# An accurate softplus built from five ScalarE calls, one more row on VectorE, and a looped group-norm statistic in a Mamba, patch-mixing and attention kernel

## The chip, the cores and the metric

The kernel runs on one core of a Trainium2 chip. The metric is the device time of one execution in microseconds (us). The "profiled execution" is one execution of the same program taken by the hardware profiler. The engines are called PE (TensorE), DVE (VectorE), ACT (ScalarE), POOL (GpSimd) and SP (SyncE, which only issues transfers here).

## The reference, cut to what matters

The input is x of shape (4, 128, 64, 64). The network has four blocks: two Mamba layers (each on a group-normed x, with a residual), one patch-mixing block with a big two-layer product, and one multi-scale self-attention. The change touches the two Mamba layers and the group norms of the other two blocks. Each Mamba layer computes, with 128 inner channels and 16 states:

```
xz = seq @ W_in.T;  u, z = split(xz)
u = silu(conv(u))
x_dbl = u @ W_x.T
dt = softplus(x_dbl[..., :R] @ W_dt.T + b_dt)
Bmat, Cmat = the next 16, the last 16 columns of x_dbl
h = exp(dt_t * A) * h + (dt_t * u_t) * B_t      # for every t
y = sum over the 16 states of h * C_t
y = (y + u * Dp) * silu(z);  out = y @ W_out.T
```

## The kernel before, in words

Both Mamba layers run in one stage, as 64 chunks (32 a layer) of 8 sequences. A chunk's working tile is 128 channels by 1024 tokens (8 sequences of 128 steps). A chunk has 16 units, one for each state s. The engines' programs are written out by hand, unit by unit, and joined by semaphores only:

- DVE, `dve_unit`: for most states it forms the drive, `dtu * B`, in PSUM (`dve_drive`, L781, "the drive" below), then the scan over time (`dve_scan`, L795). At unit 2 it also gates the previous chunk (`dve_gate`, L801).
- POOL, `pool_unit`: the product of state s-1 with its row of C (`pool_product`, L822), then its share of the preparation, then, two units ahead, the drive for the states in `POOL_UNITS` (`pool_drive`, L816). POOL also forms `dtu = dt * u` (L809, at unit 13). For the states in `POOL_UNITS` DVE only scans ("a POOL unit" below; "a DVE unit" has both drive and scan).
- PE, `pe_unit`: broadcasts the row of B for a DVE unit into one of two PSUM buffers `b_ps` (`pe_rows`, L681, which waits for the scan two units back), sums the product of the state three units back into `y_ps` (`pe_sum`, L693), then a piece of the preparation.
- ACT, `act_unit`: `decay = exp(dt * A)` for every unit (L771). For a POOL unit the decay goes into `b_ps` behind a small clearing (L767), and so it waits for the scan two units back; the other decays have four buffers.
- SP: one 512 KB broadcast of a C row for every unit, and one of a B row for each POOL unit; at unit 8 the write of the next chunk's B and C rows from `c_out` to DRAM (L612).

While chunk c is scanned, chunk c+1 is prepared piece by piece, all through one PSUM tile `prep_ps`: transposes and normalising (k=0 and 1), the convolution (k=1 and 2), silu (k=3), the B/C product (k=5), ACT's copies of it into `bc` and `c_out` (k=6, L730 and L732), a rest product (k=6) and its copy (k=7, L736), the dt product on PE (k=7, L665), softplus on ACT (k=8, L741), the z product on PE (k=10, L670) and silu of it (k=11). `k` is the unit of chunk c at which each engine does its part, behind its unit's own work. ACT also computes the next layer's norm statistics in small pieces at eight of the units (6 and 7 among them) of chunks 9 to 40 (L252, L242). Chunk 0 is prepared by itself ahead of the first unit, while DVE does the statistics of images 1 to 3 (`vector_stats`, L218) at the places k = 4, 10 and 13.

The group norms of the later blocks (class `GroupNorm`, method `vector`) begin with 128 BATCH_NORM_STATS instructions (L102), written out one by one. There are two such norms.

Of the kernel before, what the change touches and what calls it, by code (L numbers as in the profile page):

```python
# [27 lines left out]
def wait(eng, sem, value):  # L28

    if isinstance(value, int) and value <= 0:  # L30
        return
    eng.wait_ge(sem, value)
# [45 lines left out]
class GroupNorm:  # L78
# [14 lines left out]
    def vector(self, dve):  # L93
        nc, stats, mean_ps = self.nc, self.stats, self.mean_ps
        pair_sum, diff, square, spread = self.pair_sum, self.diff, self.square, self.spread
        dev, var, root = self.dev, self.var, self.root
        Xv = self.X[:, :].rearrange("p (b n f) -> p b n f", b=B, n=N)
        count_half = N
        for g in range(G):
            for b in range(self.first, B):  # L100
                at = (g + (b - self.first) * G) * 6
                nc.vector.bn_stats(out=stats[:, at:at + 6], in_=Xv[:, b, :, 2 * g:2 * g + 2]).then_inc(self.s_stats, 1)  # L102
        dve.wait_ge(self.s_stats, self.cols)
        steps = [0]

        def step(ins):
            steps[0] += 1
            ins.then_inc(self.s_chain, 1)
            dve.wait_ge(self.s_chain, steps[0])

        st = stats.rearrange("p (g k) -> p g k", k=6)
        nc.vector.tensor_tensor(diff, st[:, :, 1], st[:, :, 4], ALU.subtract)
        nc.vector.tensor_tensor(spread, st[:, :, 2], st[:, :, 5], ALU.add)
        step(nc.vector.tensor_tensor(pair_sum, st[:, :, 1], st[:, :, 4], ALU.add))
        step(nc.vector.tensor_tensor(square, diff, diff, ALU.mult))
        step(nc.vector.scalar_tensor_tensor(spread, square, count_half / 2.0, spread, ALU.mult, ALU.add))
        dve.wait_ge(self.s_mean, 1)
        step(nc.vector.scalar_tensor_tensor(dev, pair_sum, float(P), mean_ps[:, 0:self.cols], ALU.mult, ALU.subtract))
        step(nc.vector.tensor_tensor(square, dev, dev, ALU.mult))
        step(nc.vector.scalar_tensor_tensor(spread, square, 2.0 * count_half / (2.0 * P) ** 2, spread, ALU.mult, ALU.add))  # L120

        dve.wait_ge(self.s_var, 1)
        step(nc.vector.tensor_scalar(var, self.var_ps[:, 0:self.cols], 1.0 / (P * 2 * N), 1e-5,
                                     ALU.mult, ALU.add))

        dve.wait_ge(self.s_root, 1)
        step(nc.vector.reciprocal(root, root))

        step(nc.vector.tensor_tensor(square, root, root, ALU.mult))
        step(nc.vector.tensor_tensor(square, square, var, ALU.mult))  # L130
        step(nc.vector.tensor_scalar(square, square, -0.5, 1.5, ALU.mult, ALU.add))
        step(nc.vector.tensor_tensor(self.scale_g, root, square, ALU.mult))
        step(nc.vector.scalar_tensor_tensor(self.bias_g, mean_ps[:, 0:self.cols], -0.5 / P, self.scale_g,
                                            ALU.mult, ALU.mult))
# [369 lines left out]
C_AT = 2 * BLOCK  # L504
GATE_AT, OUT_AT, ADD_AT = 2, 14, 15
C_WRITE_AT = 8
POOL_UNITS = (2, 4, 6, 8, 10)
DVE_UNITS = tuple(s for s in range(S) if s not in POOL_UNITS)
B_ROWS, DRIVE_AHEAD, B_LOAD_AHEAD = 5, 2, 2


NORM_AT = [None] + [5 * (j - 1) for j in range(1, B)] + [PER_IMAGE * (j - B + 2) + 1 for j in range(B, 2 * B)]
# [18 lines left out]
def mamba_layers(nc, sem, tag, X, C, Ms, norm, s_x):  # L531
# [3 lines left out]
    with Memory(nc, tag) as m:  # L535
# [27 lines left out]
        s_lo = sem(f"{tag}_bc_low")  # L563
        s_cw = sem(f"{tag}_c_written")
        s_pdt = sem(f"{tag}_dt_matmul")
        s_dt = sem(f"{tag}_dt_ready")
        s_dtu = sem(f"{tag}_dtu_ready")
        s_pz = sem(f"{tag}_z_product")
# [16 lines left out]
        def weights(c):  # L585
            return Ms[c // CHUNKS]
# [41 lines left out]
        def pe_prep(pe, n, par, k):  # L628
# [36 lines left out]
                    last = nc.tensor.matmul(prep_ps[:, half(h)], weights(n)["w_dt"][:, :], u[:, par, half(h)], start=True, stop=True)  # L665
                last.then_inc(s_pdt, 1)
            if k == 10:
                wait(pe, s_dt, n + 1)
                for h in range(2):
                    nc.tensor.matmul(prep_ps[:, half(h)], weights(n)["w_z"][rows(h), :], xt[rows(h), :],  # L670
                                     start=True, stop=True).then_inc(s_pz, 1)
# [39 lines left out]
        def act_prep(act, n, par, k):  # L711
# [15 lines left out]
            if k == 6:  # L727
                wait(act, s_pbc, n + 1)
                wait(act, s_b, len(DVE_UNITS) * (n - 1))
                nc.scalar.activation(bc[:, par, :], prep_ps[:, :], ACT.Copy).then_inc(s_hi, 1)  # L730
                wait(act, s_cw, 16 * n)
                nc.scalar.activation(c_out[C_AT:C_AT + BLOCK, :], prep_ps[C_AT:C_AT + BLOCK, :],  # L732
                                     ACT.Copy).then_inc(s_cc, 1)
            if k == 7:
# [2 lines left out]
            if k == 8:  # L737
                wait(act, s_pdt, n + 1)
                wait(act, s_dtu, n - 1)
                wait(act, s_decay, S * (n - 1))  # L740
                nc.scalar.activation(dt[:, par, :], prep_ps[:, :], ACT.Softplus,  # L741
                                     bias=weights(n)["b_dt"][:, 0:1]).then_inc(s_dt, 1)
                act.preload_act_table_set(EXP_LN_TABLES)

            if k == 11:
                wait(act, s_pz, 2 * n + 2)
# [25 lines left out]
                                 scale=weights(c)["A"][:, s:s + 1]).then_inc(s_decay, 1)  # L772


        def dve_drive(dve, c, par, s):
            if s in POOL_UNITS:
                return
            if s == 0:
                wait(dve, s_dtu, c + 1)
            wait(dve, s_b, by_dve(c, s))  # L780
            nc.vector.tensor_tensor(b_ps[s % PAIRS][:, :], dtu[:, par, :], b_ps[s % PAIRS][:, :],  # L781
                                    ALU.mult).then_inc(s_drive, 1)
# [1464 lines left out]
```

## Time and profile before

| what | value |
|---|---|
| median of 3 runs | 5639.12 us (5637.48 to 5644.81) |
| the profiled execution's own time | 5637.48 us |
| its span, first to last instruction | 5635.7 us |
| Mamba stage within the span | about 52 to 3446 us, 64 chunks |
| patch-mixing block | about 3451 to 3887 us |
| last norm and attention | about 3888 us to the end |
| busy share: PE, DVE, ACT, POOL | 89%, 80%, 61%, 80% |

The span is 1.8 us shorter than the time of the same execution. A busy share is an average over stages with different limits. What a change in the Mamba stage costs has to be read from that stage.

### The profile page before, as it was taken

Reading aid. Unit: us, or ns where it says so; the run is one execution under the profiler, and the core shown is the slowest. Engines: PE = TensorE matmul, PEld = TensorE weight load, DVE = VectorE, ACT = ScalarE, POOL = GpSimd, SP = SyncE. Lnnn points to the kernel's source line nnn. Section 1 sums busy time; section 2 is a strip of 40 time slices with the busy share of each in tenths; the row PEclk is TensorE's granted clock in tenths of the full one; section 3 lists DMA queues with packets and bytes.
Section 4 is the critical chain, followed back from the end, with each engine's and each line's share of the span. In section 5 each row is a group of like instructions: output and inputs, shape, how many; then the busy total and the mean of one; then the engine's idle time right before and its main releaser. Section 6 shows DMA issues by size and latency. Waiting matters only on the chain. (4 is left out here: it accounts for less than half of the span.)

```text
span 5635.7 us, 68281 instructions
## 1 busy us (share of the span) xinstructions
PE 5006.5 (89%) x22742; PEld 2621.1 (47%) x22742; DVE 4530.2 (80%) x6402; ACT 3450.4 (61%) x4188; POOL 4494.9 (80%) x2067
## 2 busy tenths in 40 slices
PE   6999999999999999999999997982779999899898
PEld 3444444444444444444444444530446666566565
DVE  8999999999999999999999997005767677677665
ACT  5666676676676676666566562000667777677676
POOL 6999999999999999999999995001557777677676
PEclk9999999999999999999999999795889999999999
DMA  5656666566566555565566562592789999999999
GB/s 206 211 211 212 210 211 213 209 211 215 208 211 214 208 212 214 208 212 213 209 212 214 209 212 97 216 407 50 165 156 191 195 194 192 193 193 190 189 192 184
DMA packets 1416309, 1137.13 MB, mean 202 GB/s; under 512 B 1212666, under 2 KB 1222546, under 8 KB 1408532
## 3 DMA queue, kind: packets, MB, share of 16 engines
q1 hardware_dynamic: 1411480, 1131.52, 72.2%
q8 instruction: 182, 2.98, 0.2%
q10 hardware_dynamic: 4478, 1.25, 0.2%
q14 instruction: 169, 1.38, 0.1%
HBM read 814.23 MB, written 21.09 MB: 148 GB/s over the span
## 5 line engine op out<-in xcount | busy, mean ns | idle before, releaser
L822 POOL TENSOR_TENSOR mamba_state<-mamba_state,mamba_c_row 128x1024 f32<-128x1024 f32 x1024 | 2404.9, 2366 | 107.3 <-DVE mamba_state L795 96.8
L693 PE MATMUL mamba_y_ps<-mamba_state,ident 128*128 128x512 f32 x4096 | 1954.4, 602 | 146.9 <-POOL mamba_state L822 145.6
L795 DVE TENSOR_TENSOR_SCAN mamba_state<-mamba_decay,mamba_b_ps 128x1024 f32<-128x1024 f32 x704 | 1609.9, 2287 | 96.3 <-DVE mamba_b_ps L781 1.9
L1957 POOL TENSOR_TENSOR l3s_el<-l3s_s_sb,l3s_eh 128x1024 f16<-128x1024 f32 x512 | 1083.3, 2135 | 473.3 <-ACT l3s_s_sb L1942 454.3
L693 PEld LDWEIGHTS mamba_y_ps<-mamba_state,ident 128*128 128x128 f32 x4096 | 744.2, 189 | 995.6 <-issue 659.2
L1965 DVE TENSOR_SCALAR_CACHE_REDUCE l3s_s_sb<-l3s_s_ps 128x512 f32<-128x512 f32 x1024 | 705.3, 690 | 453.2 <-PE l3s_s_ps L1898 447.8
L1912 PE MATMUL l3s_o_ps<-l3s_vt,l3s_et 128*128 128x257 f16 x4096 | 806.0, 275 | 132.0 <-DMA l3s_et<-l3s_el 90.9
L781 DVE TENSOR_TENSOR mamba_b_ps<-mamba_dtu,mamba_b_ps 128x1024 f32<-128x1024 f32 x704 | 849.4, 1207 | 0.6 <-PE mamba_b_ps L681 0.6
L1941 ACT ACTIVATE l3s_eh<-l3s_s_sb,l3s_shift 128x1024 f16<-128x1024 f32 x512 | 583.5, 1140 | 429.3 <-DVE l3s_shift L1976 405.7
L795 DVE TENSOR_TENSOR_SCAN mamba_state<-mamba_b_ps,mamba_b_row 128x1024 f32<-128x1024 f32 x320 | 729.1, 2278 | 103.4 <-POOL mamba_b_row L816 103.3
L771 ACT ACTIVATE mamba_decay<-mamba_dt,mamba_A 128x1016 f32<-128x1016 f32 x704 | 782.9, 1133 | 12.5 <-DVE mamba_state L795 9.4
L816 POOL TENSOR_TENSOR mamba_b_row<-mamba_b_row,mamba_dtu 128x1024 f32<-128x1024 f32 x320 | 754.2, 2357 | 1.4 <-DMA mamba_b_row<-mamba_c_rows 1.4
L1914 PE MATMUL l3s_o_ps<-l3s_vt,l3s_et 128*128 128x129 f16 x4096 | 730.0, 221 | 0.0
L681 PE MATMUL mamba_b_ps<-mamba_bc,mamba_pick 128*128 128x512 f32 x1408 | 567.4, 484 | 71.4 <-DVE mamba_state L795 70.2
L1942 ACT ACTIVATE l3s_s_sb<-l3s_s_sb,l3s_shift 128x1024 f32<-128x1024 f32 x512 | 581.5, 1136 | 0.0
L1912 PEld LDWEIGHTS l3s_o_ps<-l3s_vt,l3s_et 128*128 128x128 f16 x4096 | 403.0, 98 | 339.9 <-issue 186.9
L1914 PEld LDWEIGHTS l3s_o_ps<-l3s_vt,l3s_et 128*128 128x128 f16 x4096 | 403.1, 98 | 104.7 <-issue 2.5
L681 PEld LDWEIGHTS mamba_b_ps<-mamba_bc,mamba_pick 128*128 128x128 f32 x1408 | 232.3, 189 | 426.3 <-issue 215.0
L1896 PE MATMUL l3s_s_ps<-l3s_xh 128*128 128x512 f16 x1024 | 391.5, 382 | 26.6 <-DVE l3s_xl L1867 25.8
L1897 PE MATMUL l3s_s_ps<-l3s_xl,l3s_xh 128*128 128x512 f16 x1024 | 390.9, 382 | 0.0
L1898 PE MATMUL l3s_s_ps<-l3s_xh,l3s_xl 128*128 128x512 f16 x1024 | 390.9, 382 | 0.0
L771 ACT ACTIVATE mamba_b_ps<-mamba_dt,mamba_A 128x1016 f32<-128x1016 f32 x320 | 349.5, 1092 | 0.0
(325 smaller groups left out, 5153.7 us busy)
## 6 DMA issues: line engine op xcount, KB each, us to landing
mamba_c_row<-mamba_c_rows SPq DMA_DIRECT2D x1024, 512.0 KB, 3.8
mamba_b_row<-mamba_c_rows SPq DMA_DIRECT2D x320, 512.0 KB, 4.8
l_ring_a<-in_L_conv_W SPq DMA_DIRECT2D x28, 1024.0 KB, 11.0
l2b_ring_b<-in_L_conv_W SPq DMA_DIRECT2D x26, 1024.0 KB, 11.1
l_ring_a<-in_L_conv_W SPq DMA_DIRECT2D x14, 704.0 KB, 12.7
l2b_ring_b<-in_L_conv_W SPq DMA_DIRECT2D x13, 704.0 KB, 12.7
l_ring_a<-in_L_conv_W SPq DMA_DIRECT2D x14, 640.0 KB, 12.1
l2b_ring_b<-in_L_conv_W SPq DMA_DIRECT2D x13, 640.0 KB, 12.1
```

The lines of the kernel that those rows point to most:

```text
L681: last = nc.tensor.matmul(b_ps[s % PAIRS][:, half(h)], C["pick"][:, DVE_UNITS.index(s) * P:(DVE_UNITS.index(s) + 1) * P], bc[:, par, half( ...
L693: last = nc.tensor.matmul(y_ps[:, half(h)], C["ident"][:, :], state[:, s % STATES, half(h)], start=False, stop=(s == S - 1))
L771: nc.scalar.activation(seq(to), seq(dt[:, par, :]), ACT.Exp, scale=weights(c)["A"][:, s:s + 1]).then_inc(s_decay, 1)
L781: nc.vector.tensor_tensor(b_ps[s % PAIRS][:, :], dtu[:, par, :], b_ps[s % PAIRS][:, :], ALU.mult).then_inc(s_drive, 1)
L795: nc.vector.tensor_tensor_scan(state[:, s % STATES, :], by, add, 0.0, ALU.mult, ALU.add).then_inc(s_scan, 1)
L816: nc.gpsimd.tensor_tensor(row, row, dtu[:, par, :], ALU.mult).then_inc(s_bdrive, 1)
L822: nc.gpsimd.tensor_tensor(state[:, s % STATES, :], state[:, s % STATES, :], c_row[:, s % C_ROWS, :], ALU.mult).then_inc(s_hc, 1)
L1912: high = lambda stop: nc.tensor.matmul(o_ps[par][:, 0:2 * P + 1], et[:, 0, slot, j, :], vt[:, mt, 0:2 * P + 1], start=(mt == 0), stop=stop)
L1914: lows = lambda: nc.tensor.matmul(o_ps[par][:, P:2 * P + 1], et[:, 1, slot, j, :], vt[:, mt, P:2 * P + 1], start=False, stop=False)
L1941: nc.scalar.activation(eh[:, part, off:off + EXPW], src, ACT.Exp, bias=shift[:, par:par + 1]).then_inc(s_eh, 1)
L1957: nc.gpsimd.tensor_tensor(el[:, part, off:off + EXPW], s_sb[:, par, j * EXPW:(j + 1) * EXPW], eh[:, part, off:off + EXPW], ALU.subtract).t ...
L1965: nc.vector.tensor_scalar(s_sb[:, par, kb * W:(kb + 1) * W], s_ps[(par * NB + kb) % SLOTS][:, 0:W], 0.0, None, ALU.add, ALU.max, accum_out ...
```

## The change

It does four things. (1) Softplus, one ScalarE call, becomes `relu(v) + log1p(exp(-|v|))`, where log1p is `ln(1+e) - (((1+e) - 1) - e)`: five ScalarE calls at k=8 and 9, one VectorE call at k=10 ("lost"), and two GpSimd subtract/add calls at k=11 and 12. The two table loads around Softplus have no call in the code that asks for them any more. (2) `POOL_UNITS` goes from five states (2, 4, 6, 8, 10) to four (2, 4, 7, 9), so DVE drives 12 states and not 11. (3) Two waits move: the z product on PE waits for Ln and "lost", and ACT at k=9 waits until the write of `c_out` has landed, since the new tile `gu` is the same memory. (4) The 128 statistics instructions of `GroupNorm.vector` become a hardware loop of 8 turns with 16 instructions each, whose addresses come from the loop's register.

```diff
-        for g in range(G):
-            for b in range(self.first, B):
-                at = (g + (b - self.first) * G) * 6
-                nc.vector.bn_stats(out=stats[:, at:at + 6], in_=Xv[:, b, :, 2 * g:2 * g + 2]).then_inc(self.s_stats, 1)
+        with dve.Fori(0, G // 4) as g:
+            for e in range(4):
+                for b in range(self.first, B):
+                    nc.vector.bn_stats(out=stats[:, bass.ds(g * 24 + (e + (b - self.first) * G) * 6, 6)],
+                                       in_=Xv[:, b, :, bass.ds(g * 8 + e * 2, 2)]).then_inc(self.s_stats, 1)
...
-POOL_UNITS = (2, 4, 6, 8, 10)
+POOL_UNITS = (2, 4, 7, 9)
...
-B_ROWS, DRIVE_AHEAD, B_LOAD_AHEAD = 5, 2, 2
+B_ROWS, DRIVE_AHEAD, B_LOAD_AHEAD = 4, 2, 2
...
-        c_out = m.sb("c_out", [P, TOK])
+        gu = m.sb("gu", [P, TOK])
+        c_out = gu
+        ln_e = m.sb("ln_e", [P, TOK])
...
             if k == 10:
-                wait(pe, s_dt, n + 1)
+                wait(pe, s_ln, n + 1)
+                wait(pe, s_lost, n + 1)
...
-                wait(act, s_cw, 16 * n)
+                wait(act, s_log1p, n)
...
-                nc.scalar.activation(dt[:, par, :], prep_ps[:, :], ACT.Softplus,
-                                     bias=weights(n)["b_dt"][:, 0:1]).then_inc(s_dt, 1)
-                act.preload_act_table_set(EXP_LN_TABLES)
+                nc.scalar.activation(dt[:, par, :], prep_ps[:, :], ACT.Relu, bias=weights(n)["b_dt"][:, 0:1]).then_inc(s_pos, 1)
+                wait(act, s_pos, n + 1)
+                nc.scalar.activation(prep_ps[:, :], prep_ps[:, :], ACT.Abs, bias=weights(n)["b_dt"][:, 0:1]).then_inc(s_abs, 1)
+                wait(act, s_abs, 2 * n + 1)
+                nc.scalar.activation(prep_ps[:, :], prep_ps[:, :], ACT.Exp, scale=-1.0).then_inc(s_abs, 1)
+            if k == 9:
+                wait(act, s_abs, 2 * n + 2)
+                nc.scalar.activation(ln_e[:, :], prep_ps[:, :], ACT.Ln, bias=1.0).then_inc(s_ln, 1)
+                wait(act, s_cw, 16 * (n + 1))
+                nc.scalar.activation(gu[:, :], prep_ps[:, :], ACT.Identity, bias=1.0).then_inc(s_one, 1)
...
+        def dve_prep(dve, n, par, k):
+            if k == 10:
+                wait(dve, s_one, n + 1)
+                nc.vector.scalar_tensor_tensor(gu[:, :], gu[:, :], -1.0, prep_ps[:, :],
+                                               ALU.add, ALU.subtract).then_inc(s_lost, 1)
...
         def pool_prep(pool, n, par, k):
+            if k == 11:
+                wait(pool, s_ln, n + 1)
+                wait(pool, s_lost, n + 1)
+                nc.gpsimd.tensor_tensor(ln_e[:, :], ln_e[:, :], gu[:, :], ALU.subtract).then_inc(s_log1p, 1)
+            if k == 12:
+                wait(pool, s_log1p, n + 1)
+                wait(pool, s_pos, n + 1)
+                nc.gpsimd.tensor_tensor(dt[:, par, :], ln_e[:, :], dt[:, par, :], ALU.add).then_inc(s_dt, 1)
...
+            if prep:
+                dve_prep(dve, c + 1, 1 - par, s)
             dve_scan(dve, c, par, s)
...
                         norm.vector_stats(dve, SECOND_STATS[k])
+                    dve_prep(dve, 0, 0, k)
```

In `dve_unit`, "lost" stands between the drive and the scan of unit 10. In the preparation of chunk 0 it stands behind the statistics of image 2 and ahead of those of image 3.

## Rows read from the trace of the kernel before

**Rows 1.** Busy time by stage; columns stand in the first line.
```profile
core 0: us, PE busy (x) PEld busy (x) DVE busy (x) ACT busy (x) POOL busy (x), PEclk, DMA share, GB/s
1000.00:2000.00 1000.00, 928.39 (x2694) 421.59 (x2694) 940.81 (x530) 683.77 (x1008) 970.72 (x435) 1.00 0.60 211
```

**Rows 2.** DVE in order of time, one chunk: start us, us, engine line.
```profile
2008.17 2.29 DVE L795 TENSOR_TENSOR_SCAN mamba_state<-mamba_decay,mamba_b_ps 128x1024 f32<-128x1024 f32 x1
2010.38 1.21 DVE L781 TENSOR_TENSOR mamba_b_ps<-mamba_dtu,mamba_b_ps 128x1024 f32<-128x1024 f32 x1
...
2013.92 1.21 DVE L781 TENSOR_TENSOR mamba_b_ps<-mamba_dtu,mamba_b_ps 128x1024 f32<-128x1024 f32 x1
...
2017.46 1.19 DVE L801 TENSOR_TENSOR mamba_yz<-mamba_sz,mamba_y_ps 128x1024 f32<-128x1024 f32 x1
2018.58 2.28 DVE L795 TENSOR_TENSOR_SCAN mamba_state<-mamba_b_ps,mamba_b_row 128x1024 f32<-128x1024 f32 x1
2020.77 1.21 DVE L781 TENSOR_TENSOR mamba_b_ps<-mamba_dtu,mamba_b_ps 128x1024 f32<-128x1024 f32 x1
...
2030.04 2.27 DVE L795 TENSOR_TENSOR_SCAN mamba_state<-mamba_b_ps,mamba_b_row 128x1024 f32<-128x1024 f32 x1
...
2043.27 2.29 DVE L795 TENSOR_TENSOR_SCAN mamba_state<-mamba_b_ps,mamba_b_row 128x1024 f32<-128x1024 f32 x1 [1.12 <-POOL mamba_b_row L816]
...
2060.99 2.29 DVE L795 TENSOR_TENSOR_SCAN mamba_state<-mamba_decay,mamba_b_ps 128x1024 f32<-128x1024 f32 x1
```

**Rows 3.** POOL in order of time, the same chunk.
```profile
2010.54 2.36 POOL L822 TENSOR_TENSOR mamba_state<-mamba_state,mamba_c_row 128x1024 f32<-128x1024 f32 x1 [1.18 <-DVE mamba_state L795]
...
2022.26 4.67 POOL L822 TENSOR_TENSOR mamba_state<-mamba_state,mamba_c_row 128x1024 f32<-128x1024 f32 x2
...
2040.77 2.37 POOL L816 TENSOR_TENSOR mamba_b_row<-mamba_b_row,mamba_dtu 128x1024 f32<-128x1024 f32 x1
```

**Rows 4.** PE in order of time, the same chunk.
```profile
2011.08 1.88 PE L693 MATMUL mamba_y_ps<-mamba_state,ident 128*128 128x512 f32 x4
...
2025.03 1.88 PE L693 MATMUL mamba_y_ps<-mamba_state,ident 128*128 128x512 f32 x4
2026.74 1.88 PE L653 MATMUL mamba_prep_ps<-mamba_u,mamba_w_bc 128*128 128x512 f32 x4
...
2033.60 1.88 PE L665 MATMUL mamba_prep_ps<-mamba_u,mamba_w_dt 128*128 128x512 f32 x4
...
2042.79 1.13 PE L670 MATMUL mamba_prep_ps<-mamba_xt,mamba_w_z 64*128 64x512 f32 x4
```

**Rows 5.** ACT in order of time, the same chunk.
```profile
2028.66 1.02 ACT L730 ACTIVATE mamba_bc<-mamba_prep_ps 128x1024 fp32r<-128x1024 f32 x1 [0.41 <-PE mamba_prep_ps L653]
2029.71 1.01 ACT L732 ACTIVATE mamba_c_out<-mamba_prep_ps 32x1024 f32<-32x1024 f32 x1
2030.74 1.15 ACT L771 ACTIVATE mamba_decay<-mamba_dt,mamba_A 128x1016 f32<-128x1016 f32 x1
2031.80 0.39 ACT L252 ACTIVATE mamba_norm_shared<-X,mamba_norm_minus 128x128 f32<-128x128 f32 x1
...
2032.30 1.01 ACT L736 ACTIVATE mamba_bc<-mamba_prep_ps 32x1024 fp32r<-32x1024 f32 x1
2033.22 0.15 ACT L767 ACTIVATE mamba_b_ps<-mamba_zero 128x8 f32<-128x8 f32 x1
...
2034.43 1.28 ACT L741 ACT_TABLE_LOAD   x1
2035.72 1.11 ACT L741 ACTIVATE mamba_dt<-mamba_prep_ps,mamba_b_dt 128x1024 f32<-128x1024 f32 x1
```

**Rows 6.** DVE at the stage's start and in the two later norms.
```profile
45.23 6.26 DVE L218 BATCH_NORM_STATS2 mamba_norm_shared<-X 128x6 f32<-128x128 f32 x32
...
52.45 1.22 DVE L781 TENSOR_TENSOR mamba_b_ps<-mamba_dtu,mamba_b_ps 128x1024 f32<-128x1024 f32 x1
...
3887.85 24.82 DVE L102 BATCH_NORM_STATS2 l3v_stats<-X 128x6 f32<-128x128 f32 x128 [0.32 <-PEq L1334]
...
3919.82 1.22 DVE L1507 SCALAR_TENSOR_TENSOR l3p_pool<-l3p_pool,scale_g 128x1024 f32<-128x1024 f32 x1
```

More of the change, by code:

```diff
@@ L565, in mamba_layers @@
         s_pdt = sem(f"{tag}_dt_matmul")
+        s_pos = sem(f"{tag}_dt_relu")
+        s_abs = sem(f"{tag}_dt_abs_exp")
+        s_ln = sem(f"{tag}_ln_ready")
+        s_one = sem(f"{tag}_one_plus_e")
+        s_lost = sem(f"{tag}_lost_ready")
+        s_log1p = sem(f"{tag}_log1p_ready")
         s_dt = sem(f"{tag}_dt_ready")
```

## The prediction

> **What bounds the kernel now.** I read the table by stage first. In the Mamba stage no engine is full: in 1000 us POOL is busy 971, DVE 941, PE 928, ACT 684 [rows 1]. Two nearly full engines that hand work to each other are bound by a ring of waits, so I read both in order of time over one chunk. The last scan of a chunk starts at 2008.17 and that of the next at 2060.99: a chunk takes 52.82 us [rows 2].
>
> The ring before. POOL waits 1.18 us for that last scan and starts at 2010.54; it then works without a pause (two of its products stand in one row at 2022.26) to the end of the drive for state 10, at 2040.77 + 2.37 = 2043.14 [rows 3]. These are 14 operations, (2040.77 - 2010.54) / 13 = 2.32 us each from start to start. The scan of state 10 has waited 1.12 us for that drive and starts at 2043.27; from there DVE needs 17.72 us to the start of scan 15 and 2.29 for it, which ends at 2063.28 [rows 2], and POOL goes on. 32.6 + 0.1 + 20.0 + 0.1 = 52.8: this is the period. DVE has about 1.6 us idle a chunk, POOL 1.6 to 1.8.
>
> **The change, part by part.**
>
> *DVE's own sum.* A DVE unit takes 3.54 us start to start (2010.38 to 2013.92), a POOL unit 2.19 (2018.58 to 2020.77), the gate 1.12 (2017.46 to 2018.58) [rows 2]. "Lost" is an elementwise call on 1024 columns with one PSUM input; the nearest rows are L781 at 1.21 and a SCALAR_TENSOR_TENSOR at 1.22 us [rows 2, 6]; I take 1.2. After: 12 x 3.54 + 4 x 2.19 + 1.12 + 1.2 = 53.6. Before it was 51.0. So DVE alone forbids a chunk under 53.6, 0.8 more than today's period.
>
> *POOL's own sum.* Before 16 products + 5 drives + dtu = 22; after 16 + 4 + 1 + 2 = 23, x 2.32 = 53.4. Nearly the same again.
>
> *PE.* One more pair of B-row products a chunk, about 0.6 us. PE had 52.82 x 0.072 = 3.8 us free. The pairs up to unit 6 stay five, so the crowded first half hardly moves. Nothing of its own; its place in the ring counts below.
>
> *ACT and the chain of the preparation.* Here the ring closes anew, because scan 9 is now a POOL unit. Its decay is behind the new calls in ACT's order, and nothing ran ahead. I follow it from ACT's start on `bc`, 2028.66 [rows 5], with today's times up to there:
> - copies of `bc` and `c_out`: 2030.74;
> - unit 7 is a POOL unit now, so clearing and exp, 1.21 (2033.22 to 2034.43): 31.95. Its scan 5 was done at 2030.04 + 0.1 (the next DVE start) [rows 2];
> - a piece of statistics 0.50, the low copy 1.02: 33.5;
> - the dt product, 1.88 [rows 4]: 35.4. Today's Softplus starts at 2035.72;
> - Relu, Abs, Exp. Softplus took 1.11 on this tile [rows 5]; each waits for the one before to end, 0.05 more: 38.9;
> - clearing and exp for unit 9, 1.21: 40.1.
> DVE without a wait would want scan 9 at 39.3: from 2010.38, six DVE units, three POOL units and the gate, 21.24 + 6.57 + 1.12 us [rows 2]. So it stalls about 0.8 us here. From scan 9 to the end of scan 10: 2.19 + 3.54 + 1.2 + 0.1 = 7.05. Ln and Identity on ACT end at 42.2, ahead of "lost" at 43.7: hidden by drive 10; bare they would cost up to 1.5 us. The write of `c_out` is issued right after its copy and should have landed long before 41.
>
> *The ring after.* Product 10 on POOL starts when scan 10 ends. Product 10, the subtract, product 11, the add, product 12, dtu, 13, 14 are 8 operations; 15, drive 2, 0, 1, drive 4, 2 are 6 more: 14 x 2.32 = 32.5. Then PE sums state 2 and makes the B/C product, 2025.03 to 2028.66 = 3.63 [rows 4, 5]. Then 40.1 - 28.66 = 11.45 on the chain above, then 7.05 on DVE, and 0.15 for crossings. Together 54.8 us. PE's own variant, where it is busy without a pause from 2011.08 to 2028.66 [rows 4], gives the same: 18.6 + 17.6 + 11.45 + 7.05 + 0.1 = 54.8. DVE's ring with the stall gives 53.6 + 0.8 = 54.4. In chunks without statistics pieces at units 6 and 7 the chain is 0.4 shorter (PE, not ACT, is then last): 54.4. So 32 chunks cost 2.0 us more, 31 cost 1.6, and the last, with nothing to prepare, about 1: +115 us. The bounds: nothing but DVE's sum, 0.8 x 64 = +51; and each new ACT call 0.2 dearer than I think with PE held up as long again, +1.2 a chunk over my value, +190.
>
> *The two table loads* of 1.28 us [rows 5] go. One of them lies in today's wait for the dt product, so the new chain starts only 0.3 us earlier than Softplus did; the second pays for one of the two added calls. Whether Relu and Abs need a load of their own no row shows: this trace has Copy, Identity and Exp without a load between them, Relu and Abs nowhere. The bounds are 0 and 2 x 1.28 a chunk; I take 0, nearest to Copy and Identity. The Trainium skill ("ScalarE: Activation LUTs", Table sets: the hidden batching unit) says that cheap functions such as relu and abs are in every set; by it the loads are zero, without it rival C below would deserve more.
>
> *The start of the stage.* Chunk 0 is prepared in the open. Today image 3's statistics run on DVE from 45.23 and drive 0 starts at 52.45, 7.22 us later [rows 6]. Now "lost" is queued ahead of them. The dt product is done near 47.5, so Relu to Identity (5 x 1.16) end near 53.3, "lost" at 54.5, and only then image 3's statistics: drive 0 at 61.7. POOL's subtract, add and dtu end beside it, 54.5 + 3 x 2.35 = 61.6. Scan 0 waited 1.1 us more for its decay, and now doesn't. +8 us. Without the queueing it would be about the same, by POOL.
>
> *The looped statistics.* 128 instructions take 24.8 us, 0.194 each, twice [rows 6]. In a loop each has two addresses to be computed in the sequencer. If that is under 0.194 us it is hidden by the engine's work; the trace has no register work. The bounds: 0; and as much again as half an instruction each, +12.4 per norm, +25. DVE's smallest calls here follow each other by about 0.1 us, so three such steps would be 0.25 to 0.3, of which part overlaps. I take +5 per norm, +10. The first norm has some 2 us of cover from score products on PE; the second has none. The Trainium skill ("Runtime: NRT & Kernel Launch", Instruction fetch mechanics) warns that a taken branch out of the two-page window costs a fetch. With a body of 16 calls and their address steps the branch target should still be in it; if it is not, 2 x 7 fetches stand here, inside the bound above.
>
> *Sum.* 115 + 8 + 10 = +133 on the profiled execution's 5637.5: 5770. The median of the runs is 1.6 us higher, which changes nothing.
>
> **Rivals.**
>
> A. *Only the fullest engine counts* (20%): ACT's chain is faster than my 0.05 waits, or POOL's lateness is absorbed. A chunk takes 53.6 to 53.9: 0.9 x 64 + 18 = +76, 5713. For it: my stall is only 0.8 us. Against: today's ring takes 1.7 us above both engines' sums, and the new one puts both sums nearer to each other.
>
> B. *A longer stall at unit 10* (12%): PE's z product waits for "lost", with the B row of unit 11 behind it. I have rows 11 ready 0.4 us ahead of drive 11 (z 1.13, the pair 0.7). If Identity is late by 1.5 us, DVE stalls twice: +1.2 a chunk more, 5770 + 77 = 5847.
>
> C. *Relu or Abs loads a table* (5%): 2.57 us more in the chain, 0.9 of it inside the wait for PE: +1.7 x 63 = 107, 5877.
>
> D. *The other sign* (3%): faster. The 1.6 us that DVE waits for POOL's drives goes with the fifth POOL drive, and 2.57 us of loads go. This decides if drive and "lost" together cost DVE under 1.8 us a chunk, where I have 1.35 + 1.2. Only if "lost" took under 0.4 us (1024 columns on any row take over 1.1): then a chunk is 52.7, and -8 + 18 gives about 5647; to be faster the loops must be free too. No change (3%) is the same case.
>
> **How the numbers follow.** My forecast, a chunk of 54.1 to 55.2, has 57%: 5740 to 5815. With A and most of B, the range is 5702 to 5845. Faster by over 0.2% 3%, within 0.2% (about what a measurement tells apart) 3%, slower 94%.
>
> **What would show it.** The period from scan 15 to scan 15 should be 54.8 in the middle chunks (1000 to 2000 us), 54.4 in late ones. Scan 9 should wait 0.5 to 1 us for ACT's decay (L771 into `b_ps`), no scan for POOL's drive; POOL should wait about 1 us for scan 10 and not for scan 15. ACT should have two table loads fewer a chunk. Drive 0 of chunk 0 near 61.7 us. The looped statistics near 30 us each. It is wrong if "lost" waits for ACT, if drive 11 waits for PE, or if the loop shows gaps above 0.2 us between statistics.

## The result, and the profile after

The changed kernel takes 5743.81 us in the median of 4 runs (5743.13 to 5747.52), the kernel before 5638.86 (5637.48 to 5644.81). The ratio is 1.0185, 95% interval 1.0168 to 1.0203: slower by 105 us. Forecast were 5770 us and a range of 5702 to 5845.

The profiled execution spans 5741.6 us, 105.9 more than before. The first scan of chunk 0 and the last gate cut it into three parts. These are DVE's rows of the changed kernel, in order of time (start us, us, engine line): "lost" of chunk 0, the beginning of image 3's statistics, one of the small calls behind them, drive 0, and the last gate of the stage:

```profile
55.12 1.22 DVE L795 SCALAR_TENSOR_TENSOR mamba_gu<-mamba_gu,mamba_prep_ps 128x1024 f32<-128x1024 f32 x1 [10.11 <-ACT mamba_gu L760]
56.25 6.28 DVE L219 BATCH_NORM_STATS2 mamba_norm_shared<-X 128x6 f32<-128x128 f32 x32
...
63.85 2.37 DVE L225 TENSOR_TENSOR mamba_norm_mine<-mamba_norm_shared 128x32 f32<-128x32 f32 x1
...
66.68 1.22 DVE L804 TENSOR_TENSOR mamba_b_ps<-mamba_dtu,mamba_b_ps 128x1024 f32<-128x1024 f32 x1
...
3544.38 1.22 DVE L824 TENSOR_TENSOR mamba_yz<-mamba_sz,mamba_y_ps 128x1024 f32<-128x1024 f32 x1 [4.50 <-PE mamba_y_ps L703]
```

- *Start of the stage.* Drive 0 comes at 66.68 and not at 52.45 [rows 6]; the scan behind it starts at 68.00, where it was 54.81: +13.2 us.
- *The 64 chunks*, scan 0 to last gate: 3476.4 us, before 3387.0 (54.81 to 3441.80): +89.4.
- *The rest:* 2197.2 against 2193.9: +3.3.

One late chunk (no statistics pieces), DVE. The rows are scan 15, the gate, and then scan 9, drive 10, "lost" and scan 10 of the next chunk; "lost" before was at 2872.15, so the period is 54.02:

```profile
2890.99 2.29 DVE L818 TENSOR_TENSOR_SCAN mamba_state<-mamba_decay,mamba_b_ps 128x1024 f32<-128x1024 f32 x1
...
2900.44 1.22 DVE L824 TENSOR_TENSOR mamba_yz<-mamba_sz,mamba_y_ps 128x1024 f32<-128x1024 f32 x1
...
2922.85 2.29 DVE L818 TENSOR_TENSOR_SCAN mamba_state<-mamba_b_ps,mamba_b_row 128x1024 f32<-128x1024 f32 x1 [0.31 <-ACT mamba_b_ps L788]
2925.05 1.21 DVE L804 TENSOR_TENSOR mamba_b_ps<-mamba_dtu,mamba_b_ps 128x1024 f32<-128x1024 f32 x1
2926.17 1.21 DVE L795 SCALAR_TENSOR_TENSOR mamba_gu<-mamba_gu,mamba_prep_ps 128x1024 f32<-128x1024 f32 x1
2927.30 2.28 DVE L818 TENSOR_TENSOR_SCAN mamba_state<-mamba_decay,mamba_b_ps 128x1024 f32<-128x1024 f32 x1
```

Scan 9 (2922.85) waits 0.31 us for ScalarE's decay. In [rows 2] the waits were for POOL's drive, and there are none of these now. "Lost" follows its drive by 1.12 us and waits for nothing. ACT in the same chunk, from the copy into `bc` to the end of the decay for unit 9; the table load of [rows 5] and the one behind Softplus are gone, and Relu (L751) and Abs (L753) load nothing:

```profile
2912.04 1.02 ACT L740 ACTIVATE mamba_bc<-mamba_prep_ps 128x1024 fp32r<-128x1024 f32 x1 [3.94 <-PE mamba_prep_ps L662]
...
2918.43 1.11 ACT L751 ACTIVATE mamba_dt<-mamba_prep_ps,mamba_b_dt 128x1024 f32<-128x1024 f32 x1 [1.01 <-PE mamba_prep_ps L674]
2919.57 1.09 ACT L753 ACTIVATE mamba_prep_ps<-mamba_prep_ps,mamba_b_dt 128x1024 f32<-128x1024 f32 x1
2920.69 1.01 ACT L755 ACTIVATE mamba_prep_ps<-mamba_prep_ps 128x1024 f32<-128x1024 f32 x1
2921.61 0.17 ACT L784 ACTIVATE mamba_b_ps<-mamba_zero 128x8 f32<-128x8 f32 x1
2921.71 1.10 ACT L788 ACTIVATE mamba_b_ps<-mamba_dt,mamba_A 128x1016 f32<-128x1016 f32 x1
2922.74 1.01 ACT L758 ACTIVATE mamba_ln_e<-mamba_prep_ps 128x1024 f32<-128x1024 f32 x1
2923.65 1.02 ACT L760 ACTIVATE mamba_gu<-mamba_prep_ps 128x1024 f32<-128x1024 f32 x1
```

POOL waits where the prediction put it, at the product of state 10, and is busy through the rest; PE starts the sum of state 13 when POOL's product of state 13 is done and is then busy to 2912.0, as in [rows 4]. POOL, then PE:

```profile
2875.64 2.36 POOL L853 TENSOR_TENSOR mamba_state<-mamba_state,mamba_c_row 128x1024 f32<-128x1024 f32 x1 [0.64 <-DVE mamba_state L818]
2877.96 2.38 POOL L830 TENSOR_TENSOR mamba_ln_e<-mamba_ln_e,mamba_gu 128x1024 f32<-128x1024 f32 x1
```
```profile
2891.98 1.98 PE L703 MATMUL mamba_y_ps<-mamba_state,ident 128*128 128x512 f32 x4 [1.41 <-POOL mamba_state L853]
...
2898.42 1.98 PE L703 MATMUL mamba_y_ps<-mamba_state,ident 128*128 128x512 f32 x4
```

Over chunks 9 to 40 the period is mostly 54.35 to 54.5, a few times 55.0 (the chunks that end with the "lost" at 805.91, 1187.41 and 2059.34). The waits of DVE from 100 to 3400 us (us in total, times, longest), and the busy times of 1000 us to set beside [rows 1]:

```profile
DVE mamba_state L818 <- ACT mamba_b_ps L788: 19.2, 61, 0.5
DVE mamba_b_ps L804 <- PE mamba_b_ps L691: 17.7, 37, 1.1
```
```profile
1000.00:2000.00 1000.00, 906.89 (x2661) 419.98 (x2659) 956.50 (x551) 683.40 (x991) 983.08 (x438) 1.00 0.56 196
```

DVE has risen from 941 to 957 and POOL from 971 to 983, and neither is full. In a middle chunk the drive of unit 8 waits 0.45 us for PE besides, which is the 0.4 us by which these chunks are longer. The looped statistics, second norm; it was 24.82 us written out [rows 6]:

```profile
3995.88 24.81 DVE L102 BATCH_NORM_STATS2 l3v_stats<-X  x128 [0.60 <-PEq L1368]
```

### The profile page after: what moved, and what is told of

Its sections match the earlier page's. It is cut to its first block and busy times, and to the rows that moved or that the text cites. A ratio compares the mean times of both kernels' runs of the same rounds, so it can differ in the third digit from the quotient of the medians.

```text
span 5741.6 us, 69105 instructions
## 1 busy us (share of the span) xinstructions
PE 5020.8 (87%) x22870; PEld 2652.7 (46%) x22870; DVE 4680.1 (82%) x6531; ACT 3523.7 (61%) x4252; POOL 4638.6 (81%) x2131
## 5 line engine op out<-in xcount | busy, mean ns | idle before, releaser
L703 PE MATMUL mamba_y_ps<-mamba_state,ident 128*128 128x512 f32 x4096 | 1926.3, 598 | 144.1 <-POOL mamba_state L853 143.6
L818 DVE TENSOR_TENSOR_SCAN mamba_state<-mamba_decay,mamba_b_ps 128x1024 f32<-128x1024 f32 x768 | 1755.6, 2286 | 95.3 <-DVE mamba_b_ps L804 1.5
L703 PEld LDWEIGHTS mamba_y_ps<-mamba_state,ident 128*128 128x128 f32 x4096 | 759.4, 189 | 894.3 <-issue 622.1
L804 DVE TENSOR_TENSOR mamba_b_ps<-mamba_dtu,mamba_b_ps 128x1024 f32<-128x1024 f32 x768 | 927.9, 1208 | 19.2 <-PE mamba_b_ps L691 18.5
L788 ACT ACTIVATE mamba_decay<-mamba_dt,mamba_A 128x1016 f32<-128x1016 f32 x768 | 846.5, 1134 | 12.7 <-DVE mamba_state L818 6.1
L691 PE MATMUL mamba_b_ps<-mamba_bc,mamba_pick 128*128 128x512 f32 x1536 | 637.8, 496 | 100.8 <-DVE mamba_state L818 100.8
L847 POOL TENSOR_TENSOR mamba_b_row<-mamba_b_row,mamba_dtu 128x1024 f32<-128x1024 f32 x256 | 607.4, 2373 | 0.1
L818 DVE TENSOR_TENSOR_SCAN mamba_state<-mamba_b_ps,mamba_b_row 128x1024 f32<-128x1024 f32 x256 | 582.5, 2276 | 19.5 <-ACT mamba_b_ps L788 19.1
L691 PEld LDWEIGHTS mamba_b_ps<-mamba_bc,mamba_pick 128*128 128x128 f32 x1536 | 252.2, 189 | 517.7 <-DVE mamba_state L818 276.0
L1512 POOL TENSOR_TENSOR l3v_pair<-X 128x2048 f32<-128x2048 f32 x4 | 14.4, 3604 | 380.6 <-SPq L1505 380.6
```

The costliest lines, as they stand in the source:

```text
L691: last = nc.tensor.matmul(b_ps[s % PAIRS][:, half(h)], C["pick"][:, DVE_UNITS.index(s) * P:(DVE_UNITS.index(s) + 1) * P], bc[:, par, half( ...
L703: last = nc.tensor.matmul(y_ps[:, half(h)], C["ident"][:, :], state[:, s % STATES, half(h)], start=False, stop=(s == S - 1))
L788: nc.scalar.activation(seq(to), seq(dt[:, par, :]), ACT.Exp, scale=weights(c)["A"][:, s:s + 1]).then_inc(s_decay, 1)
L818: nc.vector.tensor_tensor_scan(state[:, s % STATES, :], by, add, 0.0, ALU.mult, ALU.add).then_inc(s_scan, 1)
```

## The experiments

Each ratio is to the kernel before, timed on the same chip, with its 95% interval. The edits are to the changed kernel unless said otherwise.

**1. ScalarE's chain made longer (e6_abs_twice).**

```diff
-                wait(act, s_abs, 2 * n + 1)
+                wait(act, s_abs, 3 * n + 1)
+                nc.scalar.activation(prep_ps[:, :], prep_ps[:, :], ACT.Abs).then_inc(s_abs, 1)
+                wait(act, s_abs, 3 * n + 2)
```

> Changed kernel with the Abs call made twice (the second changes nothing in the value): ScalarE's chain is 1.12 us longer per chunk. Ring theory: scan 9 comes 1.12 us later and the whole ring with it, +1.12 x 63 + 1 = +72 us, 5815. Rival (DVE's sum bounds the chunk and ScalarE's lateness is nearly absorbed): under +20 us, 5763 at most.

5818.2 us, ratio 1.0311 (1.0294 to 1.0328): +74 us, and scan 9 waits 1.35 us where it waited 0.31:

```profile
1211.73 2.29 DVE L820 TENSOR_TENSOR_SCAN mamba_state<-mamba_b_ps,mamba_b_row 128x1024 f32<-128x1024 f32 x1 [1.35 <-ACT mamba_b_ps L790]
```

One more call of 1.1 us on an engine busy 68% of the time costs about its whole length in each chunk: 1.04 us of it is seen at scan 9. The ring through ScalarE binds; "DVE's sum alone" is out as the whole account. The run changes one thing more. PE now idles 2.2 us ahead of the z product, where it idled 1.1, and in many chunks its granted clock falls behind that (0.98 over 1000 to 2000 us, where it was 1.00). The sum behind the z product of one late chunk takes 3.50 us where others take 1.88:

```profile
2884.90 3.50 PE L703 MATMUL mamba_y_ps<-mamba_state,ident 128*128 128x512 f32 x4
```

DVE's waits for PE's B rows grow with it, from 0.8 to 8.8 us between 2300 and 3400 us. So the +74 us need not all be the call's, and this run doesn't part them. Experiment 2 has no such mix, as its clock stays at 1.00.

**2. The same chain made shorter (e10_later_calls).** Abs alone stays ahead of the decay of unit 9.

```diff
+                nc.scalar.activation(ln_e[:, :], prep_ps[:, :], ACT.Abs, bias=weights(n)["b_dt"][:, 0:1]).then_inc(s_abs, 1)
+            if k == 9:
                 nc.scalar.activation(dt[:, par, :], prep_ps[:, :], ACT.Relu, bias=weights(n)["b_dt"][:, 0:1]).then_inc(s_pos, 1)
...
-                nc.scalar.activation(prep_ps[:, :], prep_ps[:, :], ACT.Exp, scale=-1.0).then_inc(s_abs, 1)
-            if k == 9:
+                nc.scalar.activation(prep_ps[:, :], ln_e[:, :], ACT.Exp, scale=-1.0).then_inc(s_abs, 1)
```

> Changed kernel with Relu and Exp moved behind the decay of unit 9 on ScalarE (Abs alone stays at k=8 and writes ln_e; Relu, Exp, Ln and Identity are at k=9). The same calls, another order: the decay of unit 9 comes 2.2 us earlier, 'lost' no later. Ring theory: no scan waits for ScalarE, the period falls to DVE's own sum and small crossings, 53.5 to 53.7 us: -0.8 x 32 - 0.4 x 31 = -38 us, 5706. Rival (DVE's sum with its crossings is already all there is): under 0.2 us a chunk, 5731 to 5744. Second rival (PE idles longer ahead of the z product and its clock falls, as with unit 11): slower, over 5760.

5721.2 us, ratio 1.0140 (1.0123 to 1.0157): some 23 us less than the changed kernel, where 38 were expected. Late chunks take 53.61, as expected, and scan 9 no longer waits for ScalarE; middle ones take 53.9 to 54.6. Two late gates of DVE, and PE's sum of state 15 that the second one needs:

```profile
2774.81 1.22 DVE L824 TENSOR_TENSOR mamba_yz<-mamba_sz,mamba_y_ps 128x1024 f32<-128x1024 f32 x1
...
2828.42 1.22 DVE L824 TENSOR_TENSOR mamba_yz<-mamba_sz,mamba_y_ps 128x1024 f32<-128x1024 f32 x1
```
```profile
2826.39 1.98 PE L703 MATMUL mamba_y_ps<-mamba_state,ident 128*128 128x512 f32 x4
```

The sum ends at 2828.37, the gate starts at 2828.42. What bounds these chunks is this handover and not DVE's sum (experiment 5).

The same kernel's busy times in a stretch of middle chunks (length, then PE, its weight load, DVE, ACT, POOL; granted clock; DMA share, GB/s):

```profile
1000.00:1500.00 500.00, 457.06 (x1340) 211.71 (x1339) 480.75 (x278) 343.78 (x500) 495.27 (x221) 1.00 0.57 198
```

In the middle chunks POOL is busy 495.3 of 500 us, and drives still wait for PE (17.9 us in 37 waits, as in the changed kernel). The drive of unit 8 waits for its B row. PE makes that row behind the dt product, which waits for ScalarE's low copy (L746), and the copy stands behind a piece of the statistics. PE's dt product, then DVE's drive:

```profile
2091.63 1.98 PE L674 MATMUL mamba_prep_ps<-mamba_u,mamba_w_dt 128*128 128x512 f32 x4 [0.15 <-ACT mamba_bc L746]
```
```profile
2094.12 1.23 DVE L804 TENSOR_TENSOR mamba_b_ps<-mamba_dtu,mamba_b_ps 128x1024 f32<-128x1024 f32 x1 [0.46 <-PE mamba_b_ps L691]
```

All of this lies ahead of the calls that were moved. It is the fastest version here with the accurate softplus, and still 1.4% behind the kernel before.

**3. The correction term left out (e7_no_lost, e12_no_lost_later).** Removed are Identity on ACT, "lost" on DVE and the subtract on POOL; e12 adds the order of experiment 2.

```diff
-                nc.scalar.activation(gu[:, :], prep_ps[:, :], ACT.Identity, bias=1.0).then_inc(s_one, 1)
...
-                nc.vector.scalar_tensor_tensor(gu[:, :], gu[:, :], -1.0, prep_ps[:, :],
-                                               ALU.add, ALU.subtract).then_inc(s_lost, 1)
...
-                nc.gpsimd.tensor_tensor(ln_e[:, :], ln_e[:, :], gu[:, :], ALU.subtract).then_inc(s_log1p, 1)
```

> Changed kernel without the correction term of log1p (left out: Identity on ScalarE, 'lost' on DVE, the subtract on GpSimd; softplus is relu(v) + ln(1 + exp(-|v|))). Ring theory: DVE's sum is 52.4, POOL's 22 x 2.32 = 51.0; the ring through POOL and PE loses 2.32 + 1.12 us, so the ring from scan 15 over the B/C product and ScalarE to scan 9 decides: 52.5 to 53.0 us a chunk. -1.3 x 63 = -80 us, and some -13 us at the start of the stage: about 5650. Rival (each removed call is worth its own time on the fullest engine only, 1.12 us): 5743 - 71 - 13 = 5660, with chunks of 53.3 and 52.9.

5643.6 us, ratio 1.0001 (0.9991 to 1.0010). Most chunks take 52.96 in the middle, 52.55 late (gates at 2815.63 and 2868.18), both inside the expected 52.5 to 53.0. The chunks give 94 us of the gain, the start of the stage 7 (13 were expected).

So the correction term is worth as much as the whole loss (1.0185 against 1.0001, 1.8%, some 100 us). Something is left beside it: against experiment 4's e2, which has the same units and the old Softplus, e7 is 0.4% or some 20 us slower (1.0001 against 0.9963), for Relu, Abs, Exp and Ln and the add. In the sum of the change the new units pay for that.

> The kernel without the correction term (left out: Identity, 'lost' and the subtract) and with Relu and Exp behind the decay of unit 9. Ring theory: the period falls from 52.96 and 52.55 to DVE's own sum, 52.4: -0.55 x 32 - 0.15 x 31 = -22 us, 5621, faster than the kernel before and within 5 us of the run that moves units alone. Rival: no change, 5643.

5628.3 us, ratio 0.9974 (0.9963 to 0.9986); middle 52.56, late 52.37, and DVE waits for nothing in a late chunk. Two late gates, 52.37 apart:

```profile
2795.16 1.20 DVE L818 TENSOR_TENSOR mamba_yz<-mamba_sz,mamba_y_ps 128x1024 f32<-128x1024 f32 x1
...
2847.53 1.20 DVE L818 TENSOR_TENSOR mamba_yz<-mamba_sz,mamba_y_ps 128x1024 f32<-128x1024 f32 x1
```

The order of ACT's calls is worth 15 us here too, of the 22 expected.

**4. The share of the units (e1_softplus_only, e2_units_only, e9_before_unit_11).** e1 keeps the old five `POOL_UNITS` in the changed kernel; e2 and e9 change only the units of the kernel before.

```diff
-POOL_UNITS = (2, 4, 7, 9)             # e1
+POOL_UNITS = (2, 4, 6, 8, 10)
...
-POOL_UNITS = (2, 4, 6, 8, 10)         # e2 and e9, in the kernel before
+POOL_UNITS = (2, 4, 7, 9)             # e9: (2, 4, 7, 11)
```

> Changed kernel with the old POOL_UNITS (2, 4, 6, 8, 10): only the move of one drive from POOL to DVE is undone. Theory: POOL then has 16 + 5 + 3 = 24 calls of 2.32 us, 55.7 us a chunk, and is never idle: 5638 + 2.9 x 63 + 14 = 5835. Rival (DVE's own sum is what counts; it would be 52.3): 5655.

5852.4 us, ratio 1.0367 (1.0349 to 1.0384). 17 us more than expected. Middle chunks take mostly 55.6 to 56.0, near POOL's sum of 55.7; late ones go to and fro between 55.0 and 57.3, at a granted clock of 0.97, with a gate that waits up to 1.9 us for PE. POOL is full in the middle chunks; in the same 500 us of the changed kernel it was busy 491.4:

```profile
1000.00:1500.00 500.00, 447.56 (x1284) 202.19 (x1282) 459.47 (x260) 333.30 (x491) 500.00 (x223) 0.99 0.57 201
```

> Kernel before with POOL_UNITS (2, 4, 7, 9) alone, Softplus kept. Theory: POOL has 21 calls, 48.7 us; DVE's own sum is 12 x 3.54 + 4 x 2.19 + 1.12 = 52.4, and Softplus with its two loads lets the decay of unit 9 end just when scan 9 wants it: 52.4 to 52.6 us a chunk, -0.3 x 64 = -20 us, 5619. Rival (the ring through ScalarE binds, as in the changed kernel): 53 us or more, 5650 or more.

5625.6 us, ratio 0.9963 (0.9949 to 0.9977); chunks 52.62 and late 52.37.

> Kernel before with POOL_UNITS (2, 4, 7, 11), Softplus kept. Ring theory: nothing waits at scan 9 any more; DVE's sum, 52.4 us, is the period: -0.4 x 64 = -25 us, 5614, and no later than the run with (2, 4, 7, 9). Rival (another wait of one chunk's crossings): 52.8, 5639.

5622.2 us, ratio 0.9957 (0.9940 to 0.9974); 52.56 and 52.37. So the new share of units is a gain by itself, 0.4% or some 20 us, and inside the change it saves 1.8%, some 100 us (1.0367 against 1.0185). e9 beats both kernels, with the old Softplus.

**5. Where the fourth unit lies (e5_unit_11, e11_unit_11_filled).**

```diff
-POOL_UNITS = (2, 4, 7, 9)
+POOL_UNITS = (2, 4, 7, 11)
...
+                if n > 0:                       # e11 alone, at k == 10 on PE
+                    wait(pe, s_edge, 1)
+                    for i in range(4):
+                        nc.tensor.matmul(y_ps[0:CHUNK_N, half(i % 2)], zero[:, :], u[:, par, half(i % 2)], start=False,
+                                         stop=False)
```

> Changed kernel with POOL_UNITS (2, 4, 7, 11) in place of (2, 4, 7, 9). Ring theory: scan 9 has a drive ahead of it now, 1.34 us more for ScalarE's chain, so no scan waits for ScalarE, and the period falls to DVE's own sum, 53.5 to 53.7 us: -0.8 x 32 - 0.4 x 31 = -38 us, 5705. Rival A (DVE's own sum is all that counts already, with crossings that any order has): no change beyond 0.3 us a chunk, 5725 to 5744. Rival B (the wait moves to unit 11, behind the z product): same or slower, 5744 to 5780.

5821.1 us, ratio 1.0318 (1.0301 to 1.0335): 77 us slower than the changed kernel. My expectation fell: the ring that it was built on isn't the one that binds here. Half of the late chunks take 54.95, the others 55.9 to 56.5. I saw that PE idles 3.43 us ahead of the z product and that its granted clock is 0.57 from 2872 to 2876, so that the next products take 2.08 and 2.66 us and not 1.13 and 1.98. PE, then the stretch of 4 us with the clock third from last:

```profile
2872.25 2.08 PE L680 MATMUL mamba_prep_ps<-mamba_xt,mamba_w_z 64*128 64x512 f32 x4 [3.43 <-DVE mamba_gu L795]
2874.26 2.66 PE L703 MATMUL mamba_y_ps<-mamba_state,ident 128*128 128x512 f32 x4
```
```profile
2872.00:2876.00 4.00, 3.75 (x7) 1.47 (x8) 4.00 (x3) 2.02 (x3) 3.02 (x2) 0.57 0.43 142
```

> The kernel with POOL_UNITS (2, 4, 7, 11) once more, with four matmul calls of zeros added into y_ps (they add nothing to the value) between the sum of state 7 and PE's wait for 'lost', 0.86 us each, so PE has only some 0.5 us idle there in place of 3.4. Clock theory (PE's idle time lets the granted clock fall to 1.2 GHz, and the slow z product and sum make drive 12 and the gate late): the waits of 0.94 and 0.43 us go, 1.4 to 1.6 us a chunk, 5821 - 95 = 5726, and the mean clock in the stage is 1.00. Rival (the order of waits around unit 11 is what costs): no gain, or some 0.3 us a chunk lost, 5821 to 5840.

5831.0 us, ratio 1.0337 (1.0320 to 1.0354). The filling works, z takes 1.13 again and drive 12 no longer waits, yet the late chunk takes 54.95 as before (gates at 2807.46 and 2862.39); the wait is now all at the gate:

```profile
2890.44 1.13 PE L685 MATMUL mamba_prep_ps<-mamba_xt,mamba_w_z 64*128 64x512 f32 x4
```
```profile
2862.39 1.22 DVE L829 TENSOR_TENSOR mamba_yz<-mamba_sz,mamba_y_ps 128x1024 f32<-128x1024 f32 x1 [1.42 <-PE mamba_y_ps L708]
```

So the clock is not the cause of the 54.95. The gate is where it shows: it waits for PE's sum of state 15. PE starts the sum of state 13 when POOL has the product of state 13, and works without a pause to the sum of state 15. From POOL's product of state 10 to the gate it is 24.8 us in all three kernels (2875.64 to 2900.44 changed; 2803.60 to 2828.42 in e10; 2874.38 to 2899.21 in e5). From the gate to the next product of state 10 it is 28.8 us with units (2, 4, 7, 9) (2774.81 to 2803.60 in e10), and 30.2 with unit 9 as a DVE unit (2899.21 to 2929.38 in e5). 24.8 + 30.2 = 55.0, where e5 and e11 show 54.95; 24.8 + 28.8 = 53.6, which is what e10 shows. By this ring a drive is cheap between scan 10 and the gate, and dear between the gate and scan 10. It is read from the traces, and no run shortens it alone.

This is 0.93 us a chunk over the changed kernel's 54.02, some 59 of the 77 us. The rest lies in longer chunks, and there the clock does count, at another place than the one that I filled. In e11 19 chunks take over 56.5 us. In the chunk behind the one above, PE's granted clock is 0.76 from 2908 to 2912, the sum of state 13 takes 2.66 us and not 1.98, and the gate comes after 56.60:

```profile
2908.88 2.66 PE L708 MATMUL mamba_y_ps<-mamba_state,ident 128*128 128x512 f32 x4 [1.97 <-POOL mamba_state L858]
```
```profile
2918.99 1.22 DVE L829 TENSOR_TENSOR mamba_yz<-mamba_sz,mamba_y_ps 128x1024 f32<-128x1024 f32 x1 [2.06 <-PE mamba_y_ps L708]
```

That is why the mean clock of the stage was 0.99 and not 1.00, and no run shows what this kernel would take with the clock held everywhere.

**6. The start and the loop (e4_stats_early, e3_unrolled).**

```diff
-SECOND_STATS = {4: 1, 10: 2, 13: 3}                    # e4
+SECOND_STATS = {4: 1, 6: 2, 9: 3}
...
-        with dve.Fori(0, G // 4) as g:                 # e3
...
+        for g in range(G):
...
```

> Changed kernel, with the statistics of images 2 and 3 moved ahead of 'lost' in chunk 0 (places 4, 6, 9 in place of 4, 10, 13). Theory (statistics of image 3 are queued behind 'lost', and their small calls wait for GpSimd): DVE fills the 10 us in which it now waits for ScalarE, drive 0 of chunk 0 comes at about 56.3 + 3 x 2.4 = 63.5 us or earlier instead of 66.7, and none of the small calls takes over 0.3 us; chunks keep 54.45 and 54.02 us. Total -3 to -5 us: 5740. Rival (the queue alone costs all of the 14 us): -10 us or more, 5733. No theory of the steady chunks touches this run.

Drive 0 comes at 63.82, 2.9 us earlier (63.5 was expected), and the small calls behind the statistics take 0.2 us each. In the time it can't be told: 5744.6 us (5740.4 to 5749.9), ratio 1.0181 (1.0164 to 1.0198).

```profile
55.19 1.22 DVE L795 SCALAR_TENSOR_TENSOR mamba_gu<-mamba_gu,mamba_prep_ps 128x1024 f32<-128x1024 f32 x1 [3.04 <-ACT mamba_gu L760]
63.82 1.23 DVE L804 TENSOR_TENSOR mamba_b_ps<-mamba_dtu,mamba_b_ps 128x1024 f32<-128x1024 f32 x1 [7.40 <-POOL mamba_dtu L840]
```

> Changed kernel with the 128 statistics calls written out again in both norms. Theory from the traces (24.82 us a norm looped, 24.81 written out): no difference, 5744 within 3 us. Rival (the 4.5 us by which the patch-mixing block is longer come from the loop): 5739.

5745.0 us, ratio 1.0170 (1.0153 to 1.0187): the loop costs nothing that can be told. Its 128 statistics, written out, take as long as the looped ones of the section on the result:

```profile
3993.65 24.82 DVE L102 BATCH_NORM_STATS2 l3v_stats<-X 128x6 f32<-128x128 f32 x128 [0.32 <-PEq L1367]
```

## Why the prediction held, and where it didn't

The range held, and so did the mechanism that carries most of the sum. The number came nearer than its terms: 115 + 8 + 10 was forecast, and 89 + 13 + 0 with 3 us that have no term came out. The start was too cheap where the other two were too dear, which is luck. The time lies 4 us inside the lower end of the forecast's own 5740 to 5815.

- **DVE and POOL sums.** 53.6 and 53.4 were forecast. Without "lost" DVE's sum is a true floor: the late chunks of e2, e9 and e12, three different kernels, take 52.37, where 52.4 was worked out. With it the sum is 53.3 and not 53.6, since "lost" adds only 0.9 us: from drive 10 to scan 10 it is 2.25 (2925.05 to 2927.30), and from a drive to its scan without it 1.34 (2929.49 to 2930.83). That e10's late chunks take 53.61 is the gate's ring, and the likeness to the forecast sum is chance. That neither kernel is bound by one full engine was right.
- **The ring through ScalarE.** Right in kind: scan 9 waits for the decay behind the new calls, POOL waits at product 10 (0.64 us in the late chunk, 1.08 in a middle one), "lost" and drive 11 do not wait, and experiments 1 and 2 move the time with this chain in both directions. Its size was too large: 54.8 and 54.4 forecast, 54.45 and 54.02 measured. Two terms were mis-sized. `bc` to the end of the decay is 11.2 us with statistics pieces (2099.24 to 2110.42) against 11.45, since Exp takes 1.01 and ends into the next call. Scan 9 to POOL's product 10 is 6.8 (2922.85 to 2929.65) against 7.05, since "lost" adds 0.9 and not 1.2. The stall at scan 9 is 0.31 us, where 0.8 was forecast. That chunks without statistics pieces are 0.4 shorter was right. The 64 chunks cost +89 and not +115.
- **A ring that I didn't see.** The gate waits for PE's sum of state 15. In the changed kernel this ring (53.6) lies 0.4 us under the one that I named, so it did no harm there, but it broke my expectation for unit 11 by 116 us (5821 measured, 5705 expected).
- **The start of the stage.** The queueing behind "lost" was foreseen, +8; measured +13.2. Two parts are missing in the forecast, and both are in the trace. The dt product of chunk 0 took 3.78 us and not 1.98 as in the kernel before, at a granted clock of 0.50, its 1.2 GHz level. PE's row, and the stretch of 4 us with the granted clock third from last:

```profile
46.02 3.78 PE L674 MATMUL mamba_prep_ps<-mamba_u,mamba_w_dt 128*128 128x512 f32 x4 [1.10 <-ACT mamba_bc L746]
```
```profile
46.00:50.00 4.00, 3.78 (x4) 1.18 (x4) 0.00 (x0) 0.16 (x1) 0.00 (x0) 0.50 0.84 212
```

  And two of the small calls behind image 3's statistics took 1.23 and 2.37 us, not 0.2, while POOL was at dtu and drive 2 (rows in the section on the hardware). Neither part belongs to the change alone. e2 and e9 keep Softplus, and in their profiles the dt product takes 3.78 too, two small calls take about 2.4 each, and scan 0 starts at 58.76 and 58.92, not at 54.81. In the profile of e3, which has the changed kernel's Mamba stage, the dt product takes 1.98 and scan 0 starts at 65.96, not at 68.00. PE's dt product in e2, then in e3, behind the same idle time:

```profile
47.11 3.78 PE L665 MATMUL mamba_prep_ps<-mamba_u,mamba_w_dt 128*128 128x512 f32 x4 [1.10 <-ACT mamba_bc L736]
```
```profile
45.79 1.98 PE L673 MATMUL mamba_prep_ps<-mamba_u,mamba_w_dt 128*128 128x512 f32 x4 [1.10 <-ACT mamba_bc L745]
```

  Profiles with a like clock there give +9 (68.00 against e2 and e9) and +11 (e3 against the kernel before); the forecast was +8. What sets the clock there stays open. Experiment 6 shows that the queue and the slow calls behind it are worth only 2.9 of the 14 us by which drive 0 is later: with the statistics moved away, drive 0 waits for POOL's three calls (7.40 us), as the prediction had it for a stage without the queue.
- **The loop.** This step failed: +10 forecast, 0 measured. It took the address steps for several of 0.1 us that overlap the calls only in part. They are in the trace of the changed kernel, on DVE's sequencer (DVEq; ns min/median/max, first and last start):

```profile
L102 DVEq FUSED_REGOPS  x240: 93/93/105, 3554.4 to 4018.3; - x120
```

  These are 240 steps of 93 ns for the 256 calls of both norms, about one a call, and one fits under the 194 ns from one call to the next. The turns of the loop cost nothing that shows either: 24.81 us looped, 24.82 written out.
- **The rest.** +3.3 us between the last gate and the end have no step. The patch-mixing block (first statistics row to the second) took 436.7 to 444.5 us over these kernels, with and without the loop, so I take it for spread; what causes it was not tried.
- **The table loads.** Relu and Abs load none. By the Trainium skill ("ScalarE: Activation LUTs", Table sets: the hidden batching unit) they are in every set; the trace agrees: no load stands ahead of L751 at 2918.43 or L753 at 2919.57.

## What to carry to other kernels

When two engines are each over 95% busy and feed each other, their sums are only floors: write down each ring of waits with its length, the second longest too, and ask of every added call in which ring it stands. A call on an engine that is idle a third of the time can cost about its whole length (experiment 1), and the same calls in another order can give back 15 to 23 us (experiments 2 and 3). Moving a unit of work is worth or costs what it does to the stretch between two handovers, not to the engine's total (experiment 5).

## What the runs showed of the hardware

- A small VectorE call waited for a GpSimd call to end. Behind image 3's statistics, DVE, then POOL in the same time:

```profile
62.56 1.23 DVE L223 TENSOR_TENSOR mamba_norm_minus<-mamba_norm_shared 128x32 f32<-128x32 f32 x1
63.72 0.20 DVE L224 TENSOR_TENSOR mamba_norm_m<-mamba_norm_shared 128x32 f32<-128x32 f32 x1
```
```profile
61.37 2.36 POOL L840 TENSOR_TENSOR mamba_dtu<-mamba_dt,mamba_u 128x1024 f32<-128x1024 f32 x1
63.81 2.34 POOL L847 TENSOR_TENSOR mamba_b_row<-mamba_b_row,mamba_dtu 128x1024 f32<-128x1024 f32 x1
```

  The first ends at 63.79, POOL's dtu at 63.73; the call between the two POOL calls takes 0.20; L225 (first fence of the section on the result, 63.85, 2.37 us for 128x32) ends at 66.22, drive 2 at 66.15. The same calls took 0.2 us in e4, with POOL idle (it starts at 56.56 there). L223 to L225 have two inputs in SBUF; the drives, scans and gates, with an input in PSUM, show nothing of this. In e12 a call with one SBUF input waited too, while POOL was busy from 52.14 to 54.48:

```profile
52.30 2.22 DVE L227 TENSOR_SCALAR mamba_norm_mine<-mamba_norm_mine 128x32 f32<-128x32 f32 x1
```

  By the Trainium skill ("GPSIMD Engine Reference", 1. Specifications) the two engines share their SBUF interfaces and contend where a VectorE call has two SBUF inputs; the trace agrees for L223 and L225.
- PE's granted clock was 0.57 over the 4 us around the z product of e5, behind an idle time of 3.43 us, and z took 1.13 us again in e11, when four matmul calls filled that time. Behind the idle times of 1.1 to 1.6 us ahead of z in the changed kernel the clock stayed at 1.00. The length of the last idle time doesn't settle it: in another chunk of e5 z took 1.13 us behind 3.43 us idle (2983.03), and in e11 the sum of state 13 took 2.66 us behind 1.97 us idle (2908.88) and 1.98 us behind 1.98 us idle (2853.93).
- A hardware loop with register addresses ran 128 statistics calls in 24.81 us, the same as written out.
